# Strip pooling and strip filters: SyncE's loads and stores ordered by channel instead of by block of four

**Profiler page.** How to read it: one execution, slowest core, us unless ns; L and a number is a source line. 1 busy time by engine, 2 the same in 40 slices (tenths; PEclk the granted TensorE clock), 3 DMA queues, 4 the chain that set the end, 5 groups by cost and what they waited for, 6 DMA issues and landing times. The chain is left out here.

```text
span 28322.6 us, 349873 instructions
## 1 busy us (share of the span) xinstructions
PE 21072.8 (74%) x123212; PEld 17803.4 (63%) x123212; DVE 16079.4 (57%) x28104; ACT 11402.1 (40%) x28980; POOL 17378.3 (61%) x16423
## 2 busy tenths in 40 slices
PE   2668867787678866788677876688677886778778
PEld 2567655676566765676556764677556765567666
DVE  6676457744576347654577446763576445763442
ACT  2444434434344334434344334534345343443331
POOL 0677557756677557766577566775577565775500
PEclk9779977898779977898779987799778987799886
DMA  6647554655546555566546555466445655465555
GB/s 210 164 116 213 171 139 127 176 178 175 144 117 200 169 146 133 147 197 176 136 127 190 165 170 141 118 208 178 135 130 167 182 173 141 121 199 165 153 176 160
DMA packets 2408270, 4551.90 MB, mean 161 GB/s; under 512 B 568544, under 2 KB 1602272, under 8 KB 2258272
## 3 DMA queue, kind: packets, MB, share of 16 engines
q1 hardware_dynamic: 1881936, 3437.67, 40.6%
q0 software_dynamic: 524288, 1074.79, 14.8%
q10 hardware_dynamic: 272, 16.78, 0.2%
HBM read 2943.64 MB, written 1600.65 MB: 160 GB/s over the span
## 5 line engine op out<-in xcount | busy, mean ns | idle before, releaser
L1214 POOL DMA_INDIRECT at_G<-table,at_idxg x16384 | 17267.8, 1054 | 8554.6 <-issue 4922.8
L1252 ACT ACTIVATE at_E<-at_S,at_mx 128x64 f32<-128x64 f32 x16384 | 4057.2, 334 | 2521.2 <-DVE at_mx L1361 2515.5
L1308 PE MATMUL kc_attention<-kc_ident,at_M 128*128 128x128 f32 x16384 | 2866.0, 347 | 2100.7 <-DVE at_M L1369 2100.6
L1308 PEld LDWEIGHTS kc_attention<-kc_ident,at_M 128*128 128x128 f32 x16384 | 2701.0, 257 | 2276.4 <-issue 2273.6
L1396 DVE SCALAR_TENSOR_TENSOR at_x<-kc_attention,kc_pb,at_x 128x256 f32<-128x256 f32 x1024 | 495.3, 484 | 5849.3 <-PE kc_attention L1333 5627.1
L1299 PE MATMUL kc_attention<-at_vals,at_PT 128*128 128x68 f32 x16384 | 2384.4, 307 | 913.0 <-DVE at_S L1353 685.6
L1299 PEld LDWEIGHTS kc_attention<-at_vals,at_PT 128*128 128x128 f32 x16384 | 2319.3, 224 | 1074.6 <-issue 701.1
L1258 ACT ACTIVATE at_KM<-kc_attention,kc_headmask 128x256 f32<-128x256 f32 x4096 | 1604.9, 474 | 3429.0 <-PE kc_attention L1308 3428.8
L1369 DVE TENSOR_TENSOR at_M<-at_G,at_wtsc 128x2048 f32<-128x2048 f32 x1024 | 2343.2, 2288 | 896.8 <-DMA at_G<-table,at_idxg 893.3
L361 PE MATMUL kc_ring<-kc_wkv,tb_xn 128*128 128x256 f32 x9216 | 2267.9, 394 | 330.8 <-DVE tb_T L377 274.0
L1323 PE MATMUL kc_attention<-at_KM,at_Qm 128*128 128x256 f32 x8192 | 2237.3, 422 | 196.9 <-ACT at_KM L1258 196.2
(11 more groups left out here) (226 smaller groups left out, 33211.9 us busy)
## 6 DMA issues: line engine op xcount, KB each, us to landing
table<-tb_T SPq DMA_DIRECT2D x2304, 256.0 KB
pl_mt<-pool_matrices SPq DMA_DIRECT2D x576, 660.0 KB
at_G<-table,at_idxg POOLq DMA_INDIRECT x16384
cv_xr<-x_padded SPq DMA_DIRECT2D x288, 640.0 KB
st_x<-in_x SPq DMA_DIRECT2D x288, 512.0 KB, 7.8
tb_x<-in_x SPq DMA_DIRECT2D x288, 512.0 KB
x<-cv_x SPq DMA_DIRECT2D x288, 512.0 KB
dc_x<-x SPq DMA_DIRECT2D x576, 256.0 KB
```

Source lines behind the costliest of these rows:

```text
L1214: pool.indirect_dma_start(self.G[n % 2][:, i, :, :].rearrange("p a c -> p (a c)"), None, entries[i % HEADS], bass.IndirectOffsetOnAxis(ap= ...
L1252: last = act.activation(self.E[:, p, h, p2, :], self.S[:, p, h, p2, :], ACT.Exp, bias=self.mx[:, i:i + 1])
L1308: mm = pe.matmul(self.kt_ps[:, p * P:(p + 1) * P], self.M[:, corner, 0, p * 2 * HEADS:(p + 1) * 2 * HEADS, :].rearrange("p n d -> p (n d)" ...
```

**Timings so far.**

- median of 3 runs: 28332.71 us (28328.62 to 28334.44)
- the profiled execution's own time: 28324.44 us
- its span, first to last instruction: 28322.6 us
- TensorE busy: 21072.8 us (74%)
- TensorE weight loads busy: 17803.4 us (63%)
- GpSimd busy: 17378.3 us (61%)
- VectorE busy: 16079.4 us (57%)
- ScalarE busy: 11402.1 us (40%)
- mean granted TensorE clock: 0.849 of full speed
- DMA: 4551.90 MB, mean 161 GB/s

**Reference program.**

```python
x = x + L0(gn(x))    # windowed attention with sampled keys and values
x = x + L1(gn(x))    # quantized 3x3 convolution
x = x + L2(gn(x))    # 8x8 DCT, rounded
x = x + L3(gn(x))    # strip pooling, 1x1 convolution, strip filters

def _pool_strip(x, p, kernel=None):
    hl, hh, vl, vh, g, b = (p[0], p[1], p[2], p[3], p[4], p[5])
    hori_l = x.mean(3, keepdims=True) if kernel is None else _strip_avg(x, kernel, 3)
    hori_out = hl * hori_l + (hh + 1.0) * (x - hori_l)
    vert_l = hori_out.mean(2, keepdims=True) if kernel is None else _strip_avg(hori_out, kernel, 2)
    vert_out = vl * vert_l + (vh + 1.0) * (hori_out - vert_l)
    return x * b + vert_out * g

def _cubic(x, wh, ww, gb, k):
    out = _strip_att(x, wh, k, axis=3)
    out = _strip_att(out, ww, k, axis=2)
    return gb[0] * out + gb[1] * x

s = _pool_strip(x, gp) + _pool_strip(x, lp7, 7) + _pool_strip(x, lp11, 11)
out = jnp.einsum('nchw,oc->nohw', s, spec_w) + spec_b[None, :, None, None]
x1, x2 = jnp.split(out, 2, axis=1)
return jnp.concatenate([_cubic(x1, w11h, w11w, gb11, 11), _cubic(x2, w7h, w7w, gb7, 7)], axis=1)
```

**Patch.** SP's programs of `pl` and `fi` are written by channel. In `pl` SP now goes through the channels k: it loads the matrices of channel k, at every fourth channel the inputs of the next block, and then stores channel k-3, as soon as its own evacuation is done. The matrices have four slots instead of three (`POOL_SLOTS`), so those of channel k wait for the products of channel k-4. In `fi` SP loads the first eight channels, and then for each channel k loads channel k+8 (once the first product and the L1103 of channel k are done) and stores channel k. The same DMAs are issued, of the same sizes; one more slot of matrices lies in SBUF. The programs of TensorE, VectorE, ScalarE and GpSimd keep their order; what they wait for is unchanged but for the slot number.

```diff
@@ -34,6 +34,7 @@
 BAND = P + REACH
 MATRIX = 8 * BAND + 2 * P
 MATRIX_SLOTS = 3
+POOL_SLOTS = 4
 NEVER = float("inf")
 
 
@@ -749,18 +750,18 @@
 
     m = Buffers(nc, "pl", ctx, home, sems)
     x = m.sb("x", [P, 2, NC4, 2 * W])
-    mt = m.sb("mt", [P, MATRIX_SLOTS, MATRIX])
+    mt = m.sb("mt", [P, POOL_SLOTS, MATRIX])
     Y = m.sb("Y", [P, 2, 2, 2, W])
     so = m.sb("so", [P, 2, NC4, 2 * W])
     x_loaded = [m.sem(f"x_loaded{i}") for i in range(2)]
-    m_loaded = [m.sem(f"m_loaded{i}") for i in range(MATRIX_SLOTS)]
+    m_loaded = [m.sem(f"m_loaded{i}") for i in range(POOL_SLOTS)]
     y_ready = m.sem("y_ready")
     y_copied = m.sem("y_copied")
     s_ready = m.sem("s_ready")
     so_ready = m.sem("so_ready")
     so_stored = [m.sem(f"so_stored{i}") for i in range(2)]
-    filters = lambda k, which: mt[:, k % MATRIX_SLOTS, which * 4 * BAND:(which + 1) * 4 * BAND].rearrange("p (a i b) -> p a i b", a=2, i=2)
-    columns = lambda k, which: mt[:, k % MATRIX_SLOTS, 8 * BAND + which * P:8 * BAND + (which + 1) * P]
+    filters = lambda k, which: mt[:, k % POOL_SLOTS, which * 4 * BAND:(which + 1) * 4 * BAND].rearrange("p (a i b) -> p a i b", a=2, i=2)
+    columns = lambda k, which: mt[:, k % POOL_SLOTS, 8 * BAND + which * P:8 * BAND + (which + 1) * P]
     near = (slice(0, BAND), slice(P - REACH, W))
 
     def sync(sp, pos, after):
@@ -768,26 +769,30 @@
         begin(sp, after)
 
         def load_matrices(k):
-            if k >= MATRIX_SLOTS:
-                sp.wait_ge(s_ready, k - MATRIX_SLOTS + 1)
-            sp.dma_start(mt[:, k % MATRIX_SLOTS, :], pm[k, :, :]).then_inc(m_loaded[k % MATRIX_SLOTS], 16)
-
-        for n in range(NB + 3):
-            if n < NB:
-                yield n * NC4 - 3.5
-                if n > 1:
-                    sp.wait_ge(s_ready, (n - 1) * NC4)
-                for j in range(NC4):
-                    sp.dma_start(x[:, n % 2, j, :].rearrange("p (s w) -> p s w", s=2), channel_rows(x3, n * NC4 + j)).then_inc(x_loaded[n % 2], 16)
-                for j in range(NC4):
-                    yield n * NC4 + j - 1.7
-                    load_matrices(n * NC4 + j)
-            if n >= 2 and n < NB + 2:
-                o = n - 2
-                yield (o + 1) * NC4 + 1.8
-                sp.wait_ge(so_ready, (o + 1) * NC4)
-                for j in range(NC4):
-                    sp.dma_start(channel_rows(s_d, o * NC4 + j), so[:, o % 2, j, :].rearrange("p (s w) -> p s w", s=2)).then_inc(so_stored[o % 2], 16)
+            if k >= POOL_SLOTS:
+                sp.wait_ge(s_ready, k - POOL_SLOTS + 1)
+            sp.dma_start(mt[:, k % POOL_SLOTS, :], pm[k, :, :]).then_inc(m_loaded[k % POOL_SLOTS], 16)
+
+        def load_block(n):
+            if n > 1:
+                sp.wait_ge(s_ready, (n - 1) * NC4)
+            for j in range(NC4):
+                sp.dma_start(x[:, n % 2, j, :].rearrange("p (s w) -> p s w", s=2), channel_rows(x3, n * NC4 + j)).then_inc(x_loaded[n % 2], 16)
+
+        yield -3.5
+        load_block(0)
+        for k in range(C + 3):
+            o = k - 3
+            if k < C:
+                yield k - 1.7
+                load_matrices(k)
+            if k % NC4 == NC4 - 2 and k // NC4 + 1 < NB:
+                yield k - 1.5
+                load_block(k // NC4 + 1)
+            if o >= 0:
+                yield o + 1.95
+                sp.wait_ge(so_ready, o + 1)
+                sp.dma_start(channel_rows(s_d, o), so[:, o // NC4 % 2, o % NC4, :].rearrange("p (s w) -> p s w", s=2)).then_inc(so_stored[o // NC4 % 2], 16)
 
     def scalar(act, pos, after):
         yield .4
@@ -805,7 +810,7 @@
         def along_columns(k):
             if k % NC4 == 0:
                 pe.wait_ge(x_loaded[k // NC4 % 2], (k // NC4 // 2 + 1) * (16 * NC4))
-            pe.wait_ge(m_loaded[k % MATRIX_SLOTS], (k // MATRIX_SLOTS + 1) * 16)
+            pe.wait_ge(m_loaded[k % POOL_SLOTS], (k // POOL_SLOTS + 1) * 16)
             for wc in range(2):
                 if k:
                     pe.wait_ge(y_copied, 2 * k - 1 + wc)
@@ -1038,21 +1043,25 @@
         yield -1.2
         begin(sp, after)
         outv = out[bass.ds(pos["image"], 1), :, :, :].rearrange("a c h w -> (a c) h w")
-        for n in range(NB + 3):
-            if n < NB:
-                yield n - 1.2
-                if n > 1:
-                    sp.wait_ge(zx_ready, (n - 1) * NC4)
-                    sp.wait_ge(t_ready, (n - 1) * NC4)
-                for j in range(NC4):
-                    for dst, src in ((z, z_d), (x, x3)):
-                        sp.dma_start(dst[:, n % 2, j, :].rearrange("p (s w) -> p s w", s=2), channel_rows(src, n * NC4 + j)).then_inc(loaded[n % 2], 16)
-            if n >= 3:
-                b = n - 3
-                yield b + 1.75
-                sp.wait_ge(f_used, (b + 1) * NC4)
-                for j in range(NC4):
-                    sp.dma_start(channel_rows(outv, b * NC4 + j), o[:, b % 2, j, :].rearrange("p (s w) -> p s w", s=2)).then_inc(stored[b % 2], 16)
+
+        def load_channel(k):
+            if k >= 2 * NC4:
+                sp.wait_ge(zx_ready, k - 2 * NC4 + 1)
+                sp.wait_ge(t_ready, k - 2 * NC4 + 1)
+            for dst, src in ((z, z_d), (x, x3)):
+                sp.dma_start(dst[:, k // NC4 % 2, k % NC4, :].rearrange("p (s w) -> p s w", s=2), channel_rows(src, k)).then_inc(loaded[k // NC4 % 2], 16)
+
+        for k in range(2 * NC4):
+            if k == NC4:
+                yield -.2
+            load_channel(k)
+        for k in range(C):
+            if k + 2 * NC4 < C:
+                yield k / NC4 + .2
+                load_channel(k + 2 * NC4)
+            yield k / NC4 + .65
+            sp.wait_ge(f_used, k + 1)
+            sp.dma_start(channel_rows(outv, k), o[:, k // NC4 % 2, k % NC4, :].rearrange("p (s w) -> p s w", s=2)).then_inc(stored[k // NC4 % 2], 16)
         yield NB + 2
         for u in range(2):
             sp.wait_ge(stored[u], 16 * NC4 * NB // 2)
```

**Forecast.** TensorE, idled by VectorE's waits for stores and then slower in clock, was taken as the bound; 8 x (102 + 125) + 120 + 12 = 1948 us gain gave 26385 us, range 26000 to 27060.

**After the run.** Change in run time: -7.9%.

The changed kernel takes 26081.32 us (median of 4 runs, 26062.84 to 26189.12), against 28330.67 us (28322.49 to 28334.44, 4 runs): a ratio of 0.9214, 95% interval 0.9189 to 0.9239. It is faster, by 2249 us where 1948 were forecast; the time lies in the range, near its low end. The profiled execution took 26062.84 us, of which the span is 26060.9.

What follows compares the result with a forecast made beforehand.

Steps and rivals of the forecast that it cites:

- The bound and the mechanism: Pooling and filters: VectorE's waits for stores, 1192.8 and 1190.2 us, idle TensorE, which then runs at a lower clock.
- The pooling of a pass: Pooling stage in each of 8 passes: 85 us idle time back, 32 us clock, less 15 us; 102 us gain.
- 15 us of new waits: Pooling of a pass: TensorE idle 5% as in the 1x1 convolution, 27 us, of which 15 us come up anew.
- The filters of a pass: Filter stage in each of 8 passes: 90 us idle time and 57 us clock, less 22 us; 125 us gain.
- the 22 us subtracted for the 1x1 convolution's 5% and for GpSimd: Filters of a pass: 14 us for the 5% idle time and 8 us for GpSimd's gathers, taken off 147 us.
- The tail's pooling: Pooling in the tail: 64 channels at the undisturbed 5.73 us each, 367 instead of 498 us; gain taken as 120 us.
- The tail's filters: Filters in the tail: TensorE busy 326.48 of 340 us, staying at half clock; 12 us gain.
- the tail's filters run at full clock: Rival for the filters in the tail: without waits a return of the clock would last; 26225 us, chance 0.07.
- the sum of everything won: Low end of the range: full gains in all passes and the tail, 2256 us, giving 26077 us.
- The fourth slot: Pooling's matrix buffer: pays for matrix loads now standing behind stores in SP's queue; costed at zero.
- The matrices coming late: Rival: matrix loads behind stores land after TensorE wants them, 4.4 us wait per channel; 28920 us, chance 0.04.
- The shrunken wait: Rival: VectorE's wait for stores shrinks but stays, half of the gain left; 27359 us, chance 0.09.

**Why the prediction was right, and where it was short.**

*The bound and the mechanism* held. VectorE's wait for stores stopped TensorE; with the wait gone TensorE leads both stages. Two ways of ending the wait brought the gain (the order, and a third block), and putting the stores of the pooling late again took most of its part away.

*The pooling of a pass*: 102 us forecast, 110 measured. In the first pass the idle time fell from 97 to 21 us, by 76 where 85 - 15 = 70 were forecast; the busy time, where the clock shows, fell from 563 to 529, by 34 where 32 were, and the clock went to 0.99. I had let 15 us of new waits come up, and they came to less: in the third pass TensorE is idle 23 us, and 8.6 of these are a wait for the evacuation.

*The filters of a pass*: 125 forecast, 140 measured in the third pass and 144 in the first, of the 147 that I took as the most. In the first pass the idle time fell from 105 to 11 us, by 94 where 90 - 22 = 68 were forecast, and the busy time by 50 where 57 were. The step that was mis-sized is the 22 us subtracted for the 1x1 convolution's 5% and for GpSimd; the clock's part was taken a little too large. GpSimd did come close: in the stretch 9506 to 9789 its gathers are busy 208.9 us and idle 58.5 for issue alone, 267 of 283 us. But both engines fit side by side, and TensorE is idle only 12 us.

*The tail's pooling*: 120 forecast, 127 measured; the rate of 5.73 us per channel held for all 64.

*The tail's filters*: 12 forecast, 159 measured in the profiled execution. Here a step failed, not only a size. I made "the tail's filters run at full clock" a rival at 0.07, because a fully busy stretch had not brought the clock back. The runs showed that it does come back, after 15 us in one execution and after 210 in another, and that it then stays as long as nothing throws it down. In the kernel before it came up some 230 us after the start, and the next wait took it; it was back only in the last few us of the stage. In the kernel with the pooling alone, whose filters have the same waits, it was up for a while and lost in the same way:

```profile
27125.00:27135.00 10.00, 9.75 (x86) 9.75 (x87) 4.43 (x7) 1.81 (x4) 0.00 (x0) 1.00 0.40 127
27135.00:27145.00 10.00, 2.65 (x18) 2.46 (x17) 2.88 (x5) 0.57 (x1) 0.00 (x0) 0.80 0.58 189
27145.00:27155.00 10.00, 10.00 (x49) 10.00 (x48) 2.59 (x5) 1.19 (x2) 0.00 (x0) 0.50 0.29 84
```

The Trainium skill ("TensorE: Matmul & The Clock Gate", section "What's actually happening") says that activity releases the throttle. It was nearer to what happened than my reading, though 210 us at 0.50 with TensorE busy without a break agree with it only in the end.

The four differences, 8 x 8 + 8 x 15 + 7 + 147 = 338 us, are all of 2286 - 1948. So nearly half of what the forecast fell short of is a rival that had 0.07. Without it the time would have been some 26230 us, still in the range; that it lies within 5 us of 26077, the sum of everything won, is chance, since the passes gave less than that sum has for them (250 of 264 us each) and the tail's filters far more (159 of 13).

*The fourth slot* was costed at nothing, and is worth nothing in a pass and 4 us in the tail. *The matrices coming late* did not happen: TensorE waited 21.1 us for them in the whole run, 19.6 before. The 368 GB/s that I set against it were not 256 KB transfers alone; SP had issued a 660 KB matrix load right before them, at 9265.76. The shrunken wait did not happen either. A store took SP 0.36 to 0.47 us to issue, less than the 0.7 that I had read from the earlier trace rows.

*The spread of the runs.* One of the four runs of the changed kernel took 26189.12 us, over 100 more than the others. It has no trace; the slowest runs of the kernels with the filters alone and with three slots have one, and spent the difference in the tail's filters at half clock. That the run of 26189.12 did so too was not shown.

**What to carry to other kernels.**

Look for a store that stands in a strictly ordered queue behind loads which wait for later work: the buffer's owner then waits for a transfer whose data was ready long before. Move the store to where its data is ready, or give the buffer one block more; here either was worth nearly 8%. Price an idle stretch of TensorE with the lower clock that follows it (in a pass's pooling 76 us of idle time and 34 of clock here). Where a stage runs alone on TensorE, work on it up to the stage's first product can be tried: it held the clock at 1.00 in the one trace taken, and the runs' median gained 18 us, which is not clear of their scatter.

**What was not expected of the hardware.**

A stage whose products came one after another without a break ran at 0.50 for very different times before the clock came up: 15 us in the changed kernel, some 210 with the change in the filters alone, over 230 with three slots. Once at 1.00 it stayed there through all products of the stage (in the 177 us above), and an interruption of TensorE of 1.63 us was enough to lose it for 175 us, one of about 4 us to lose it for 50. In the pooling, after longer waits, it is back after some 10 us.

What of the work decides this was not tried. The traces hold one hint: where the clock had not come up early, or had been lost in the first half of the channels, it came up only in the second half, whose strips are 7 instead of 11 wide, in all of these executions without waits for stores. Whether the strip has a part in it is open.
